# Reordering ScalarE, VectorE and TensorE work in the time-mix stage of a two-layer transformer kernel

## The diff under test

On ScalarE, the copy of the latent moves from ahead of the guesses to behind them, and the norming of the next group's rows moves ahead of the squared gates. On VectorE, `hidden` moves from ahead of `add` to behind the second norm's statistics, and `add_rows` from the end of its round into the following round, between the two scans. On TensorE, the turning of the quotients is threaded between the products: two turns stand behind the first gate and up, two behind the second gate, and the turns of the next group's first norm behind the second up. No instruction is added or left out.

```diff
@@ ScalarE
                     row_statistics(g + 1)
                 if g > 0:
                     logit(g - 1)
-                    turned_logit_and_latent(g - 1)
+                    turned_logit(g - 1)
                 for c in range(KD):
                     guesses(g, c)
+                if g > 0:
+                    latent(g - 1)
+                if g + 1 < NG:
+                    normed_rows(g + 1, 0)
                 if g > 0:
                     squares(g - 1, 0)
                     squares(g - 1, 1)
                 if g + 1 < NG:
-                    normed_rows(g + 1, 0)
-                if g + 1 < NG:
                     keys(g + 1)
@@ VectorE
                 den_sum = weight_sum(g)
+                if g > 1:
+                    add_rows(g - 2)
                 if g > 0:
                     split_rows(g - 1)
                 num_sum = value_sum(g)
...
                 quotient(g, 0)
                 quotient(g, 1)
-                if g > 0:
-                    hidden(g - 1, 0)
-                    hidden(g - 1, 1)
                 for c in range(KD):
                     add(g, c)
...
                 statistics(g, 1)
                 if g > 0:
-                    add_rows(g - 1)
+                    hidden(g - 1, 0)
+                    hidden(g - 1, 1)
+            add_rows(NG - 2)
@@ TensorE
                     logits_and_latent(g - 1)
-                    hidden(g - 1, 0)
-                    hidden(g - 1, 1)
+                    first_hidden(g - 1)
                 turn_y(g, 0)
                 turn_y(g, 1)
+                if g > 0:
+                    second_gate(g - 1)
+                turn_y(g, 2)
+                turn_y(g, 3)
+                if g > 0:
+                    second_up(g - 1)
                 if g + 1 < NG:
                     turn(g + 1, 0)
-                turn_y(g, 2)
-                turn_y(g, 3)
                 if g > 0:
                     rows(g - 1)
```

More of the change, by code:

```diff
@@ L363, in logit, with turned_logit @@
                 act.activation(logit_t[:, :], out_bank[0][0:E0, :], ACT.Copy).then_inc(read_act, 1)
-            def turned_logit_and_latent(g):
+            def turned_logit(g):
                 act.wait_ge(filled, g * FILLS + LOGIT_T + 1)
@@ L368, in turned_logit_and_latent, with latent @@
                                ACT.Exp, scale=-1.0).then_inc(read_act, 1)
+            def latent(g):
                 act.wait_ge(filled, g * FILLS + LATENT + 1)
@@ L438, in _ @@
             logit(NG - 1)
-            turned_logit_and_latent(NG - 1)
+            turned_logit(NG - 1)
+            latent(NG - 1)
             latent_hi()
@@ L691, in logits_and_latent, with first_hidden, second_gate, second_up @@
                 from_norm(g, 2, C_DOWN)
[L693 to L701, removed]
+            def first_hidden(g):
+                from_norm(g, 3, C_SGATE)
+                from_norm(g, 0, C_SUP)
+            def second_gate(g):
+                pe.wait_ge(read_act, act_read(g, LOGIT_T))
+                from_norm(g, 1, C_SGATE + P)
+            def second_up(g):
+                pe.wait_ge(read_act, act_read(g, LATENT))
+                from_norm(g, 2, C_SUP + P)
             def rows(g):
@@ L748, in _ @@
             logits_and_latent(NG - 1)
-            hidden(NG - 1, 0)
-            hidden(NG - 1, 1)
+            first_hidden(NG - 1)
+            second_gate(NG - 1)
+            second_up(NG - 1)
             turn_gates()
```

## The program it belongs to

```python
x = x + _wkv(time_decay, time_first, _layernorm(x), ctx_2048)   # y_t = (e1*aa + e2*v) / (e1*bb + e2), scanned over t
x2 = _layernorm(x)
shared = x2 @ sw1.T * square(relu(x2 @ swg.T)) @ sw2.T          # "up" times squared "gate", then down
xl     = x2 @ Wdown.T                                           # the latent, for the experts of the next stage
probas = sigmoid(x2 @ Wg.T)                                     # the router's logits
x = x + shared + (experts of xl, weighted) @ Wup.T
...                                                             # retention, and a second mixture of experts
```

## Where the time went without the edit

| what | us |
|---|---|
| median of 3 executions (lowest, highest) | 1023.56 (1022.16, 1024.71) |
| the profiled execution, its own time | 1023.44 |
| its span in the trace | 1021.9 |
| TensorE busy in the span | 906.4 |
| VectorE busy | 711.9 |
| ScalarE busy | 489.7 |
| GpSimd busy | 334.5 |
| mixing stage, from the start to its last row tile added | 214.9 |
| round 1, from its `values` to those of round 2 (50.55 to 99.82): VectorE busy | 37.67 of 49.27 |
| round 2 (99.82 to 140.58): VectorE busy | 37.60 of 40.76 |
| the first two, TensorE busy | 34.41, 31.98 |

### One profiled run, no edit

How to read it: one execution, slowest core, us unless ns; L and a number is a source line. 1 busy time by engine, 2 the same in 40 slices (tenths; PEclk the granted TensorE clock), 3 DMA queues, 4 the chain that set the end, 5 groups by cost and what they waited for, 6 DMA issues and landing times. The chain is left out here.

```text
span 1021.9 us, 15005 instructions
## 1 busy us (share of the span) xinstructions
PE 906.4 (89%) x4446; PEld 720.0 (70%) x4447; DVE 711.9 (70%) x1225; ACT 489.7 (48%) x894; POOL 334.5 (33%) x319
## 2 busy tenths in 40 slices
PE   1259768899999999998799799799999999999998
PEld 1247556678888888886587678577787777777686
DVE  5978998757777777777644488788775555545367
ACT  5546643458888888886234365445621101010111
POOL 1140100027777676776300000114202222222174
PEclk9999889999999999999799999799999999999999
DMA  6210200043131322310200211202224676764387
GB/s 238 83 42 0 72 1 1 0 150 112 59 113 56 113 76 93 109 60 0 73 1 1 83 42 41 85 1 83 83 83 155 218 254 215 259 216 133 96 262 228
DMA packets 36728, 101.91 MB, mean 100 GB/s; under 512 B 5120, under 2 KB 5632, under 8 KB 34112
## 3 DMA queue, kind: packets, MB, share of 16 engines
q1 hardware_dynamic: 22880, 67.69, 18.9%
q0 software_dynamic: 6320, 20.71, 6.9%
q10 hardware_dynamic: 7488, 13.01, 3.4%
HBM read 80.56 MB, written 20.84 MB: 99 GB/s over the span
## 5 line engine op out<-in xcount | busy, mean ns | idle before, releaser
L829 POOL TENSOR_TENSOR expert_hidp_lo<-expert_hid,expert_hidp_hi 128x512 fp32r<-128x512 f32 x128 | 187.0, 1466 | 79.4 <-ACT expert_hidp_hi L853 79.4
L897 DVE TENSOR_TENSOR expert_prod<-up,expert_relu 128x512 f32<-128x512 f32 x128 | 88.2, 689 | 56.2 <-ACT expert_relu L865 56.1
L903 DVE TENSOR_TENSOR expert_hid<-expert_prod,expert_gates 128x512 f32<-128x512 f32 x128 | 100.8, 787 | 7.0 <-POOL expert_hidp_lo L829 1.1
L1869 POOL DMA_INDIRECT route_rows<-xn_scratch,slot_token x47 | 44.8, 954 | 179.5 <-PE turn L2252 133.2
L860 ACT ACTIVATE expert_relu<-gate 128x512 f32<-128x512 f32 x128 | 76.5, 598 | 48.2 <-PE gate L61 48.1
L1921 ACT ACTIVATE route_rows<-up 128x256 f32<-128x256 f32 x47 | 18.1, 384 | 169.4 <-PE up L2265 169.4
L2275 PE MATMUL row<-w_ring,route_rows 128*128 x188 | 88.3, 593 | 0.0
L853 ACT ACTIVATE expert_hidp_hi<-expert_hid 128x512 fp32r<-128x512 f32 x128 | 80.0, 625 | 2.6 <-DVE expert_hid L903 2.6
L865 ACT ACTIVATE expert_relu<-expert_relu 128x512 f32<-128x512 f32 x128 | 80.0, 625 | 0.1
L2103 DVE COPY route_rows<-row 128x512 f32<-128x512 f32 x47 | 32.5, 692 | 37.9 <-PE row L2275 37.9
L59 PE MATMUL out<-xnt_hi,w_front_hi 128*128 128x512 f32 x96 | 42.6, 444 | 16.0 <-issue 14.5
(11 more groups left out here) (395 smaller groups left out, 2373.2 us busy)
## 6 DMA issues: line engine op xcount, KB each, us to landing
expert_gates<-gate_scratch SPq DMA_DIRECT2D x16, 1024.0 KB, 5.3
y_scratch<-route_rows ACTq DMA_DIRECT2D x47, 256.0 KB, 3.1
w_ring<-in_wrt_up SPq DMA_DIRECT2D x16, 512.0 KB, 3.9
w_ring<-in_wrt_down SPq DMA_DIRECT2D x16, 512.0 KB, 5.7
expert_raw<-in_experts SPq DMA_DIRECT2D x16, 384.0 KB, 3.1
x_rows<-in_x SPq DMA_DIRECT2D x4, 1024.0 KB, 5.1
ctx_t<-in_ctx_t SPq DMA_DIRECT2D x4, 1024.0 KB, 5.0
ctx_raw<-in_ctx_t SPq DMA_DIRECT2D x4, 1024.0 KB, 4.8
```

Source lines behind the costliest of these rows:

```text
L829: pool.tensor_tensor(hidp[1][:, m % 4], hid[:, m % 4], whole(hidp[0][:, m % 4]), ALU.subtract).then_inc(hid_lo, 1)
L897: dve.tensor_tensor(prod[:, m % 2], up_bank[m % 2][:, :], relu2[:, m % 2], ALU.mult).then_inc(prod_ready, 1)
L903: dve.tensor_tensor(hid[:, m % 4], prod[:, m % 2], gates[:, i, g * GW:(g + 1) * GW], ALU.mult).then_inc(hid_ready, 1)
```

## Timing with the edit

New time over old: 0.9931, so faster.

The changed kernel took 1016.21 us (median of 5, 1014.33 to 1019.56); the kernel before, timed beside it, 1022.16 us (median of 5, 1021.23 to 1024.71). The ratio is 0.9931, with a 95% interval from 0.9913 to 0.9949.

The account below looks back on a forecast made before the run. It took VectorE to set the pace, busy 37.6 of round 2's 40.76 us. A gain of 6.4 us less 3.2 in the tail, 3.2 net off 1023.56, gave 1020.4 us, between 1018.0 and 1023.6.

Parts of the forecast that it names:

- The main cause: Rounds 1 to 3: VectorE's first quotient waits 5.75, 2.27 and 2.37 us for ScalarE's guesses, held behind the latent's copy.
- The step that failed: Rounds 1 to 3: 6.4 us gained by the end of round 3's statistics and gated products.
- the tail: End of round 3: row products wait for the gated products, the normed rows' turns stand behind them; costs about 3.2 us.
- keeps 1.9 us: Round 1: the guesses' wait falls by 4.6 us, some returns through later turns, and 1.9 us of gain stays.
- 2.7 were forecast: Round 1: the third add waits about 2.7 us more, its turns standing behind the second gate's products.
- each keeps about 2.2 us: Rounds 2 and 3: guesses ready about when VectorE arrives, the turns fit in; about 2.2 us gained in each.
- forecast as unchanged: After the normed rows' turns in the last round: TensorE's chain to the stage's end stays unchanged.
- The base: The time of the kernel before from which the prediction subtracted its net gain: 1023.56 us.
- The rival: Two rounds: late row products make GpSimd's small step meet VectorE's scan, guesses come late; 1027 us, chance of slower 0.07.

Follow-up runs that it names:

- the guesses alone: The kernel before with one move, ScalarE's copy of the latent put behind the guesses: 1019.11 us against 1023.74, ratio 0.9959.
- that second part alone: The changed kernel with only the latent's copy put ahead of the guesses again: 1024.59 us against 1023.74 for the kernel before, ratio 1.0010.

## Review

### Why the prediction was right in direction and too small

**The main cause was named rightly.** (The kernel before was traced twice and the changed kernel three times; of the latter the second execution, 1016.46 us, is near its kernel's median, and the other two took 1019.56 us each, where nine of twelve executions took 1014.33 to 1017.52.) Before, ScalarE waited for the latent's products and copied them before it began the guesses of the reciprocal, and VectorE stood still for those guesses: 10.4 us in three rounds (5.75, 2.27, 2.37) of one trace, 11.9 (6.56, 2.68, 2.63) of another. With the latent behind the guesses 1.1 us of it is left. That this is what makes the kernel faster is shown by undoing it alone: the changed kernel with only the latent's copy put ahead of the guesses again took 1024.59 us, 0.10% over the kernel before (-0.02% to 0.22%), where the whole change took 1016.67 on the same chip. By the medians all of the gain hangs on that one move.

**But the move needs the rest of the change.** Made alone in the kernel before, it gained 0.41% (0.28 to 0.55%), 4.6 us by the medians; with the rest it gains 0.68%, 7.1 us. Made alone, VectorE reaches its gated products early and waits there for the second up's matmuls, 3.75 us in round 1, 1.60 in round 2 and 0.48 in round 3. With the gated products postponed and the quotients' turns threaded between the matmuls, VectorE fills that time with adds and statistics.

**The step that failed is the size of the gain up to the tail: 6.4 us predicted (its parts, 1.9 and twice 2.2, add up to 6.3), 7.8 measured in the mean of the traces and 8.8 in the execution near the median.** It is read at the end of round 3's statistics before (179.12 and 179.96 us in two traces) and of its gated products after (172.12, 170.73 and 172.35 us in three), since the two kernels have done the same work by then. The prediction had only the first trace before to take the waits from, and two of the three traces after are of executions 2.9 us above the median, so that the mean gain is rather too small.

- Round 1, "keeps 1.9 us": 2.1 in the mean, 2.9 in the near-median execution. It fell from 49.67 us (mean of two traces) to 45.07 (mean of three; 44.29 near the median), of which 2.45 are row adds that moved on. The wait for the guesses went from 5.75 and 6.56 to 1.11 or 1.12 us, and the adds came to wait 2.38 to 2.40 us for the turns behind the second gate's products (2.7 were forecast). With the latent first again the round took 45.06 us, as if the guesses paid nothing in it; but there the wait for the guesses was 4.30 us, because none of the 36 matmuls of latent, first gate and first up took over 0.5 us; with 6 that did, in the first trace before, it was 5.75. With that wait the round would take about 46.5 us (an estimate: 45.06 and the difference of 1.45), 2.2 more than the changed kernel's 44.29, where 6 of the 36 took over 0.5 us too. So one trace can't tell what the guesses pay in this round, and the estimate is as much as in the next two.
- Rounds 2 and 3, "each keeps about 2.2 us": 2.6 and 2.9. Round 2 went from 40.96 to 38.34 us. Round 3 up to the point above went from 38.5 to 38.1 us with 2.45 us more row adds in it. The 2.2 us were taken from waits of 2.27 and 2.37 us; in the second trace before they were 2.68 and 2.63. With the latent first again the two rounds take 2.2 and 2.6 us longer, so here the guesses pay. VectorE was idle for 3.2 and 3.6 us of round 2 before, and is so for 0.7 to 1.0 now (busy for 37.5 of 38.2 us in the shortest): the middle of the stage is bound by VectorE's own work.

**The tail was nearly right: 3.2 us predicted, 2.8 measured.** From that point to the last split of the normed rows it took 8.0 us before and 10.8 after, because the last round's row products now start behind the gated products (at 170.35 us, after 2.62 us of waiting in the first trace) and the turns of the normed rows stand behind them. (The turns had stood 3.1 us behind the statistics, not 3.2.) With the last round alone put back into the old order, the stretch from its first multiplication to the last split fell from 48.9 to 46.9 us, so 2.0 us of it can be had back by order alone. In sum the traces keep 5.0 us at the last split (187.12 and 187.97 us before; 183.08, 181.11 and 183.39 after) where the prediction kept 3.2. The products behind it, forecast as unchanged, took 0.9 us longer in the mean: at a granted clock of 0.94 in all three traces after, and of 0.94 and 1.00 in the two before. So the next stage begins 4.2 us earlier.

**The base was 1.4 us high.** The prediction subtracted from 1023.56 us; the same kernel, timed beside the changed one, took 1022.16. The lower bound of 1018.0 us stood 5.6 us under that base; the gain by the medians was 5.95 and 7.07. Of the 1.8 us by which the time lies below the range, 1.4 are the base's, and that is chance.

**No term covered the clock.** The stretches at TensorE's lower clock lie differently from execution to execution of the same program, and both kernels wait for TensorE in round 1: the kernel before through the latent (5.75 us for the guesses with 6 of those 36 matmuls over 0.5 us, 6.56 with 10), the changed kernel at the adds. In its first trace the granted clock in round 1 was 0.74 on average, the 36 matmuls took 11.1 us and VectorE waited another 1.24 us for the first turns; in the second trace, at 0.77, they took 9.9 us, that wait was gone, and round 1 was 1.1 us shorter. The two executions differ by 3.1 us in all, 1.9 of it in this stage.

**The rival, a slower kernel at 1027 us, did not come about.** It had GpSimd's small step on the row statistics meeting VectorE's scan in two rounds. That did happen, but it is nothing new. In round 1 the step on the mean took 2.57 us, as before. In round 2 that step came 1.1 us ahead of the scan and took 0.23 us, but the step on the variance behind it met the scan, in the kernel before (first line) as in the changed one:

```profile
109.90 3.24 POOL L300 TENSOR_SCALAR vareps<-row_squares 128x4 f32<-128x4 f32 x1 [3.04 <-ACT xn L403]
...
109.09 2.21 POOL L300 TENSOR_SCALAR vareps<-row_squares 128x4 f32<-128x4 f32 x1 [3.05 <-ACT xn L405]
```

What failed in the rival is what it drew from this: the guesses were not late, and VectorE did not wait for them in rounds 2 and 3 (1.1 us in round 1).

**What stays open.** In the traces the next stage begins 4.2 us earlier in the mean, and 5.5 in the one execution that is near its kernel's median; the medians differ by 5.95 and 7.07 us. The rest of the program, which no kernel here changes, took 805.45 to 806.69 us in five traces of the two kernels, and 806.51 to 808.60 in the single traces of the three variants. Part of this is the clock again: about 270 us after this stage, the first matmuls of the row products of the experts ran at the lower clock in the first trace before, in the first and third after and in that of the guesses alone, and at the higher one in the other four. The same matmul, in the first and in the second trace after:

```profile
482.23 0.63 PE L60 MATMUL row<-w_up_lo,latent_p_hi 128*128 128x512 f32 x1
...
480.12 0.39 PE L60 MATMUL row<-w_up_lo,latent_p_hi 128*128 128x512 f32 x1
```

VectorE comes out of that place about 1.2 us later in the first of the two than in the second, counted from the next stage's begin, which is all that their rests differ by. What sets where the clock's low stretches fall, and whether the change moves them, is shown by no run here. The remaining differences were not followed; with the latent first again they make up part of the 7.9 us between its median and that of the whole change (the next stage began 4.4 us later than in the changed kernel's second trace).

### What to carry to other kernels

When an engine runs its list in order, look at what stands in the list ahead of the item that another engine waits for: a copy whose input comes late holds back everything behind it, and moving it adds no work. Then ask where the released engine will stop next, and reorder that too: here the move alone gave 4.6 us by the medians and, with the next wait taken out of the way, 7.1, while that second part alone gave nothing. When a stretch of one trace is compared with that of another, look at the clock in both first: here a single round of one program came out 1.1 us apart. Work postponed in a loop should be checked in its last round, where no next round hides it: here 2.0 us were given back there.

### What the runs showed of the hardware

The same small GpSimd step on 128x4 elements takes 0.23 us or several, by what VectorE does beside it. In round 0 of the changed kernel (as before), `vareps` runs under VectorE's multiplication of two SBUF operands, from 50.18 to 52.44 us, and `minus_mean` under its scan, from 52.36 to 56.78 us, and each ends with VectorE's instruction, within 0.1 us:

```profile
50.35 2.18 POOL L285 TENSOR_SCALAR vareps<-meanvar 128x4 f32<-128x4 f32 x1 [19.69 <-DVE meanvar L484]
52.61 4.18 POOL L287 TENSOR_SCALAR minus_mean<-meanvar 128x4 f32<-128x4 f32 x1
56.88 1.04 POOL L291 TENSOR_TENSOR rstd<-vareps,minus_half 128x4 f32<-128x4 f32 x1
```

In round 1 the same two steps took 0.24 and 0.23 us, with both kernels: behind the statistics there stands work that reads one operand from a result bank, a row add before and a gated product now. So the order of VectorE's list also sets how fast GpSimd answers. Round 0's two steps stand in the chain to the normed rows, for which VectorE then waits 4.95 or 4.96 us in every trace here, and the change leaves that wait untouched; what another order would save of it was not tried. The Trainium skill, "SBUF — State Buffer", section "Who interferes with whom", says that a VectorE instruction with two SBUF inputs contends with a GpSimd instruction that reads SBUF; the durations here agree with that.

The clock's place was not expected to matter this much. In three traces of one program, 12, 6 and 13 of the 36 products that follow round 1's logits took over 0.5 us (0.63 us mostly, against 0.39 at the higher of the two levels, 2.4 GHz). The Trainium skill, "TensorE: Matmul & The Clock Gate", section "What's actually happening", says that the number of slow matmuls differs from run to run of the same kernel; the traces agree.
